# Earlier split of the MLP's up weights, a held GpSimd and finer score waits in a two-layer transformer kernel

**Profiler page.** One profiled execution on the slowest core, in us unless ns is written; L12 is line 12 of the kernel. 1 busy time (PEld: TensorE's weight loads), 2 busy tenths in 40 slices (PEclk: granted clock), 3 DMA queues, 4 the chain that ended last, 5 costly groups with the idle time before them and its releaser, 6 DMA issues. The chain is left out here.

```text
span 1081.8 us, 17224 instructions; the slowest of 8 cores (1069.7 to 1081.8 us)
## 1 busy us (share of the span) xinstructions
PE 1046.3 (97%) x5359; PEld 884.4 (82%) x5359; DVE 668.1 (62%) x1660; ACT 741.3 (69%) x1686; POOL 642.9 (59%) x514
## 2 busy tenths in 40 slices
PE   7989999999999999999999999999899998999997
PEld 5868888888888888888888888888677876888876
DVE  5666657767675775766677466657663346454467
ACT  5888858867776876787687688667383155656564
POOL 3677646755854774675577377546276237756544
PEclk9999999999999999999999999999987877888889
DMA  8221313313131331313122121120141235444363
GB/s 249 60 58 56 112 31 102 105 48 88 54 104 40 93 108 44 92 61 93 58 81 63 45 67 57 49 69 1 47 144 59 59 88 154 138 147 121 112 187 120
DMA packets 77921, 93.68 MB, mean 87 GB/s; under 512 B 5924, under 2 KB 42916, under 8 KB 77832
## 3 DMA queue, kind: packets, MB, share of 16 engines
q1 hardware_dynamic: 77686, 92.51, 29.1%
q10 hardware_dynamic: 146, 0.07, 0.0%
HBM read 92.04 MB, written 0.26 MB: 85 GB/s over the span
## 5 line engine op out<-in xcount | busy, mean ns | idle before, releaser
L556 POOL TENSOR_TENSOR a_rope<-a_rope,a_sin 128x512 f32<-128x512 f32 x70 | 90.7, 1296 | 234.0 <-ACT a_rope L614 234.0
L637 ACT ACTIVATE a_prob<-a_prob,a_neg 128x384 f32<-128x384 f32 (+3 forms) x256 | 141.2, 554 | 31.4 <-DVE a_neg L830 30.3
L830 DVE CUSTOM_DVE_ANT_0 a_prob<-wide_ps_wide,a_mask 128x384 f32<-128x384 f32 (+3 forms) x256 | 115.1, 483 | 27.5 <-PE wide_ps_wide L67 25.6
L857 DVE TENSOR_TENSOR a_pT_lo<-a_ps_t,a_pT_hi 128x384 fp32r<-128x384 f32 (+1 forms) x192 | 110.9, 591 | 19.0 <-ACT a_pT_hi L646 16.8
L65 PE MATMUL a_ps_x<-a_wo_lo,a_oT_hi 128*128 128x512 f32 (+1 forms) x260 | 107.0, 411 | 1.5 <-issue 1.0
L874 DVE SCALAR_TENSOR_TENSOR all_acc<-a_ps_x,a_inv,all_acc 128x512 f32<-128x512 f32 x116 | 86.7, 747 | 31.3 <-issue 29.1
L646 ACT ACTIVATE a_pT_hi<-a_ps_t 128x384 fp32r<-128x384 f32 (+1 forms) x192 | 92.5, 517 | 14.4 <-PE a_ps_t L1055 13.2
L67 PE MATMUL a_ps_x<-a_wo_hi,a_oT_hi 128*128 128x512 f32 (+1 forms) x260 | 101.3, 390 | 0.0
L66 PE MATMUL a_ps_x<-a_wo_hi,a_oT_lo 128*128 128x512 f32 (+1 forms) x260 | 100.8, 388 | 0.0
L544 POOL TENSOR_TENSOR a_wo_lo<-wide_ring,a_wo_hi 128x512 fp32r<-128x512 f32 x65 | 84.8, 1304 | 23.7 <-ACT a_wo_hi L603 23.7
L559 POOL TENSOR_TENSOR a_rope<-a_rope 128x512 f32<-128x512 f32 x70 | 91.7, 1310 | 10.4 <-POOL a_rope L556 0.4
(11 more groups left out here) (429 smaller groups left out, 3190.2 us busy)
## 6 DMA issues: line engine op xcount, KB each, us to landing
wide_ring<-in_L_attn_w_q SPq DMA_DIRECT2D x64, 256.0 KB, 3.5
wide_ring<-in_L_attn_w_o SPq DMA_DIRECT2D x64, 256.0 KB, 2.7
all_x<-in_L_wmod SPq DMA_DIRECT2D x10, 1024.0 KB, 6.9
wide_ring<-in_L_attn_w_lv SPq DMA_DIRECT2D x32, 256.0 KB, 2.8
wide_ring<-in_L_attn_w_lo SPq DMA_DIRECT2D x32, 256.0 KB, 2.7
wide_ring<-in_L_ffn_w SPq DMA_DIRECT2D x24, 256.0 KB, 3.1
wide_ring<-in_L_attn_w_v SPq DMA_DIRECT2D x16, 256.0 KB, 3.1
wide_ring<-in_L_attn_w_k SPq DMA_DIRECT2D x16, 256.0 KB, 3.3
```

The source lines that it names most:

```text
L556: pool.tensor_tensor(swapped[:, n % 2], swapped[:, n % 2], k["sin"][:], ALU.mult).then_inc(sin_done, 1)
L637: act.activation(row, row, ACT.Exp, bias=neg[:, u % 2, i:i + 1], scale=-1.0, accum_out=total[:, u % 4, i:i + 1]).then_inc(exp_done, 1)
L830: dve.tensor_tensor_reduce(prob[:, u % 2, SCORE_AT[i]:SCORE_AT[i] + (i + 1) * P], ps_s[:, bank, at:at + (i + 1) * P], k["mask"][:, S - (i ...
L857: dve.tensor_tensor(pT.lo[:, part], ps_t[:, (3 * u + pc) % 2, 0:part.stop - part.start], pT.hi[:, part].bitcast(F32), ALU.subtract).then_i ...
```

**Timings so far.**

| | before |
|---|---|
| time, two runs | 1077.42 and 1174.01 us (median 1125.71) |
| profiled execution, time | 1083.73 us |
| profiled execution, span of the slowest core | 1081.8 us |
| spans of the 8 cores | 1069.7 to 1081.8 us |
| mean granted clock of the cores | 0.948 to 0.968 |
| busy share: TensorE, VectorE, ScalarE, GpSimd | 97%, 62%, 69%, 59% |

**Task.**

```python
h = _layernorm(x, axis=-1) * (1 + ca) + sa
x = x + ga * _L1_attn_ref(h, L1_attn_w_q, L1_attn_w_k, L1_attn_w_v, L1_attn_w_o)
h = _layernorm(x, axis=-1) * (1 + cb) + sb
x = x + gb * _L1_ffn_ref(h, L1_ffn_W_gate, L1_ffn_W_up, L1_ffn_W_down)

# _L1_attn_ref: 32 query heads, 8 key heads of 128, causal
scores = jnp.einsum('bqhgd,bkhd->bhgqk', q, k) * scale
...
return attn.reshape(B, S, Hq * D) @ w_o

# _L1_ffn_ref, with a width of 1376
up = jnp.einsum('td,fd->tf', xf, W_up)
gate = jax.nn.silu(jnp.einsum('td,fd->tf', xf, W_gate))
y = jnp.einsum('tf,df->td', gate * up, W_down)
```

**Modification.** The split of gate and up weights that is done ahead of the MLP goes from the 4 pieces of the first gate weights to 8, the first up weights with them. Their halves go to `more`, which now takes the place of the attention's query weights `wq`, too. GpSimd waits for the last scaling of the probabilities before it splits the last four pieces of output weights. The scores of a group wait for the two parts of the group before that share the banks of the first three blocks, and only the last block waits for all three parts.

```diff
@@ own_attention
-        wq, wo = sc.split("wq", [P, NC, GH * HD]), sc.split("wo", [P, WS, D])
+        wq, wo = more, sc.split("wo", [P, WS, D])
...
+        def early_piece(n):
+
+            up, c = divmod(n, NC)
+            return (more if up else hT)[:, c], wide_weights["u" if up else "g", 0][:, c]
...
             @block.gpsimd
-                for piece in pieces:
+                for piece in pieces[:-GH]:
                     split_low(piece)
-                for c in range(NC):
-                    pool.wait_ge(early_hi, c + 1)
-                    pool.tensor_tensor(hT.lo[:, c], wide_weights["g", 0][:, c], hT.hi[:, c].bitcast(F32),
-                                       ALU.subtract).then_inc(early_lo, 1)
+
+                pool.wait_ge(norm_done, TB * GROUPS)
+                for piece in pieces[-GH:]:
+                    split_low(piece)
+                for n in range(2 * NC):
+                    to, source = early_piece(n)
+                    pool.wait_ge(early_hi, n + 1)
+                    pool.tensor_tensor(to[1], source, to[0].bitcast(F32), ALU.subtract).then_inc(early_lo, 1)
...
-                def early_high(c):
-
-                    act.wait_ge(proj_done, use["v", GROUPS - 1] - 1)
-                    act.wait_ge(w_in["g", 0], 16)
-                    act.activation(hT.hi[:, c], wide_weights["g", 0][:, c], ACT.Copy).then_inc(early_hi, 1)
+                def early_high(n):
+
+                    to, source = early_piece(n)
+                    act.wait_ge(proj_done, use["vT", GROUPS - 1])
+                    act.wait_ge(w_in["u" if n >= NC else "g", 0], 16)
+                    act.activation(to[0], source, ACT.Copy).then_inc(early_hi, 1)
...
-                        for c in range(2, NC) if g else ():
-                            early_high(c)
+                        for n in range(2, 6) if g else ():
+                            early_high(n)
...
                     if g == GROUPS - 2:
                         early_high(0)
                         early_high(1)
+                for n in range(6, 2 * NC):
+                    early_high(n)
                 next_norm.rows_scalar(act)
...
                 def scores(g):
                     pe.wait_ge(bank_free, use["qT", g])
-                    wait(pe, pT_lo, PARTS * g)
...
-                    for i in SCORE_ORDER:
+                    for n, i in enumerate(SCORE_ORDER):
                         bank, at = SCORE_BANK[i]
+                        if n in (0, TB - 1) and g:
+                            pe.wait_ge(pT_lo, PARTS * (g - 1) + (2 if n == 0 else PARTS))
@@ gated_mlp
-    EARLY = NC
+    EARLY = 2 * NC
...
-        more = sc.split("more", [P, NC, S])
```

More of the change, by code:

```diff
@@ L1522, in own_attention @@
 def own_attention(nc, outer, a, ident, modT, gates, hT, acc, x, ps_wide, ring, raw_in, norm, next_norm, x_own, wide_weights, w_in,
-                  early_hi, early_lo):
+                  early_hi, early_lo, more):
     WS = 8
@@ L1989, in _, with gated_mlp @@
                 next_norm.rows_tensor(pe, lambda t: keep_busy(pe, ps_x[:, 2], ident, 14))
-def gated_mlp(nc, outer, a, ident, modT, gates, ps_wide, hT, norm, x_own, wide_weights, w_in, out, y_out):
+def gated_mlp(nc, outer, a, ident, modT, gates, ps_wide, hT, norm, x_own, wide_weights, w_in, out, y_out, more):
     LAST = len(CUTS) - 1
@@ L2226, in program @@
                 wide_weights = {("g", 0): x, ("u", 0): acc, ("g", 1): ls.sb("wg", [P, NC, 512]), ("u", 1): ls.sb("wu", [P, NC, 512])}
+                more = ls.split("more", [P, NC, S])
                 w_in = {(w, i): ls.sem(f"{w}_in{i}") for w in ("g", "u") for i in range(len(CUTS))}
@@ L2232, in program @@
                 own_attention(nc, ls, a, ident, modT, gates, hT, acc, x, ps_wide, ring, own_in, norms[2], last_norm, x_own,
-                              wide_weights, w_in, early_hi, early_lo)
-                gated_mlp(nc, ls, a, ident, modT, gates, ps_wide, hT, last_norm, x_own, wide_weights, w_in, out, y_out)
+                              wide_weights, w_in, early_hi, early_lo, more)
+                gated_mlp(nc, ls, a, ident, modT, gates, ps_wide, hT, last_norm, x_own, wide_weights, w_in, out, y_out,
+                          more)
 def token_order(j):
```

**After the run.** New time over old: 1.0033, so close to no change.

The change made the kernel slower: over more than 40 executions of each, the median went from 1083.52 to 1088.0 us, and the ratio is 1.0033, with a 95% interval of 1.002 to 1.0047.

What follows compares the result with a forecast made beforehand. TensorE was taken to bound the kernel where the change acts. The terms -0.5 - 0.2 - 1.5 + 1.5 sum to -0.7 us against a middle of 1080.6 us, giving 1080 us, range 1071 to 1089.

Steps and rivals of the forecast that it cites:

- the cost put on VectorE's chain of adds and norm: Norm's serial chain on VectorE: GpSimd's twelve splits, to about 1046.3 us, cover it and slow its scaling; 1.5 us lost.
- The hold, 0.2 us gained: Last softmax of the attention: holding GpSimd back saves at most the 0.2 us for which the last transposes wait.
- The score waits, 0.5 us gained: Second attention, from 780 us: three of four score blocks go after two parts, saving the last part's low split, about 0.5 us.
- The MLP, 1.5 us gained by early up weights: MLP: four splits fewer shorten TensorE's idle gaps of about 3 us, but down weights hold ScalarE until 1065.94 us; 1.5 us gained.
- The rival, 1088 us: Attention block's end: splits stretch to 1.75 us, holding everything after by 5 us, plus 2 us in the chain; slower, chance 0.03.

**Why the prediction was wrong.**

The prediction was no change, 1080 us, with a range up to 1089. The median of 1088.0 us lies in the range, but the kernel got slower, by 0.33%. The 1080 us also started from the middle of two executions of the kernel before, 1080.6 us; over 42 it is at 1083.52 us.

**The main cause.** GpSimd, held until the last scaling of the probabilities, then runs twelve splits (subtractions that give the low half of a piece of weights) end to end. VectorE's first add of the gated attention output into `x_own` reads both operands from SBUF and falls into that run. In the profiled execution it stood on one of eight cores for 9.58 us instead of some 0.7, until the run was over; with it stood the low half of the attention output, the last products (TensorE idle for 8.15 us), the norm and the MLP's loads. One such core is enough, as the slowest sets the time: 22 of 36 executions had a core above 1083.5 us, which the kernel before does not reach at the same clocks, with a median of 1088.6 us, and the 14 without one had 1083.4 us, like the kernel before. That these late cores had a held add is shown for the profiled execution alone; that the held add is the loss is shown by taking it away: on another chip, with the adds' product left in PSUM and nothing else altered, the adds took 0.69 and 0.42 us on all cores, and the ratio to the kernel before was 0.9987 (0.9969 to 1.0004).

**The step that failed** is the cost put on VectorE's chain of adds and norm, 1.5 us lost to GpSimd's run. It took the price of a meeting with GpSimd from a row that went from 0.62 to 2.49 us; that row holds two scalings, and each of them was held for less than one split. For the seven cores where both engines took turns the cost was right: from the first add to the MLP's loads it was 11.0 to 11.3 us, and 9.3 to 10.0 before, so 1.2 to 1.8 us more at like clocks. On the eighth it was 19.5 us. A wait past the end of a split could have been read from the kernel before, in the last scalings of the probabilities on core 0. The row below holds two of them; the first took 2.06 us, through the rest of one split and the whole of the next, and ended 0.2 us after GpSimd's run of eight:

```profile
1008.30 10.10 POOL L1622 TENSOR_TENSOR a_wo_lo<-wide_ring,a_wo_hi 128x512 fp32r<-128x512 f32 x8 [9.28 <-ACT a_wo_hi L1643]
...
1016.56 2.25 DVE L1790 TENSOR_SCALAR a_prob<-a_prob,a_inv 128x384 f32<-128x384 f32 x2
```

The slowest core, from which the prediction was made, doesn't show it: there GpSimd was in its last split by then, and the same scaling took 0.77 us.

**The hold, 0.2 us gained.** Holding GpSimd back was to save the 0.2 us for which the last transposes wait for the last scaling. That too was the slowest core's number. There it was 0.2 us before and after; on four other cores it had been 1.9 to 2.9 us, and after the change no core waited over 1.3 us. The hold takes a stand from the last scaling, and puts a longer one on the first add.

**The score waits, 0.5 us gained.** Letting scores go after two of three parts made TensorE's one wait for the low halves of the probabilities 2.6 us, from 3.0 us. Right.

**The MLP, 1.5 us gained by early up weights, with the down weights setting the pace.** From the issue of the MLP's loads to a core's end it was 35.1 us in the mean of the eight cores before and 34.4 us after, between 31.7 us where the down weights landed 12.9 us after their issue, and 36.5 us where they took 18.4. The 0.7 us come from two cores, at 31.7 and 33.0 us, whose down weights landed after 12.9 and 12.7 us; the other six have a mean of 35.1 us, as before. Before the change no core was under 34.6 us. So the wait for the down weights was right, and the gain mis-sized: 0.7 us in place of 1.5, all of it where the down weights came early. Over all the profiled kernels with early up weights the mean is 34.3 us (40 cores), over those without it 35.3 us (24 cores).

**The rival, 1088 us,** had the time by luck: it let GpSimd's splits stretch to 1.75 us and hold the end of the attention's block by 5 us. On the core that lost most they took 1.24 us; it was VectorE that stood. GpSimd's run did set the block's end on four other cores, for some 0.4 us.

What remains open is what decides whether an add is held or passed between two splits. When the changed kernel was run again, on a chip that granted 0.99, the add began 0.2 us into a split on cores of either kind, so the moment of its start alone does not decide. In kernels with the hold an add stood on one, three, four or (the second add, with the first one's product in PSUM) all eight cores; without it, in the kernel before, the changed kernel without the hold, and the kernel before with a run of twelve splits, on none of 24. The eight of the kernel before tell little, as there the add began in the last split or after it.

**What to carry to other kernels.**

Before work is moved onto GpSimd beside a serial chain on VectorE, list the chain's operations that read two operands from SBUF, and the scalings from SBUF to SBUF, and price each at up to the rest of GpSimd's run of back-to-back instructions, not at one instruction. Leaving one operand in PSUM took the adds here out of its way; the norm's scaling behind them was then held in their place, for up to 2.29 us. Read the trace on all cores, not the slowest alone: a wait that moves from one core to another changes which one is slowest. And when the times fall into two groups, look at both, core by core, before any mean.

**What the runs showed of the hardware.**

An add with two SBUF operands stood through the rest of the GpSimd instruction into which it fell and seven more that followed without a gap, 9.58 to 10.21 us in all, while on other cores of the same chip, in the same execution, the same add was let in after the first. With one operand in PSUM an add took 0.42 to 0.69 us in the midst of such a run. The norm's scaling, from SBUF to SBUF, was held behind those adds through the rest of one split and the whole of the next, 2.27 us instead of 0.55. The Trainium skill, page "SBUF — State Buffer", section "Who interferes with whom", has VectorE and GpSimd share one pair of SBUF ports as an exclusive lock, which a VectorE instruction needs when it has two SBUF inputs. The runs with the product in PSUM agree. By the same page of the Trainium skill, section "Summary: rules for kernel authors", the one that issues second is blocked until the first one's instruction finishes. That holds for the adds of 0.9 to 1.6 us; for those of 9.58 us the measurement differs, and it decides: the wait can last for a whole run.

TensorE came back slowly from its stand: on the core with the held add the granted clock was 0.50 from 1044 to 1050 us, the lower of its two levels (1.2 GHz), with 8.15 us of idleness up to 1045.69 us, and a 256-column product took 0.41 us there; in the kernel before it took 0.30 us at 0.81.
